# Sort stage of a graph kernel: the payload product changes operand sides and moves to Pool

**Profiler page.** The page is one execution under the profiler, slowest core; times in us unless marked ns, Lnnn a source line. Parts: engine busy times, 40 slices in busy tenths (PEclk is TensorE's granted clock), DMA queues, the critical chain, the costliest instruction groups (busy, mean ns, idle before and its releaser), DMA issues.

```text
span 10194.7 us, 286380 instructions
## 1 busy us (share of the span) xinstructions
PE 8769.5 (86%) x70742; PEld 7213.0 (71%) x70742; DVE 8007.5 (79%) x33402; ACT 7210.5 (71%) x23353; POOL 6840.6 (67%) x7079
## 2 busy tenths in 40 slices
PE   7992777888883899999996899999996899999995
PEld 7981666677672777777774777777774677777774
DVE  8885999999997677777775677777775677777775
ACT  1211999999992777777774777777774687777774
POOL 2332777777772777777774777777774677777774
PEclk9995999999996999999998999999998999999997
DMA  1003444444442555555555555555555555555555
GB/s 34 4 4 58 109 109 108 108 108 108 108 108 56 148 145 146 143 148 144 147 145 93 148 145 146 144 147 144 147 143 95 144 148 145 146 145 145 145 146 95
DMA packets 1107047, 1223.45 MB, mean 120 GB/s; under 512 B 451940, under 2 KB 844410, under 8 KB 1106652
## 3 DMA queue, kind: packets, MB, share of 16 engines
q1 hardware_dynamic: 857232, 749.69, 25.4%
q0 software_dynamic: 229648, 461.78, 20.9%
q10 hardware_dynamic: 20028, 10.07, 0.6%
HBM read 956.69 MB, written 260.45 MB: 119 GB/s over the span
## 4 chain that ended last, share of the span: by engine, by line
PE 44%; DMA 16%; issue 14%; DVE 12%; POOL 10%; ACT 3%; DVEq 1%; SPq 1%; POOLq 0%; ACTq 0%
PE bank L659 35%; DMA agg<-agg_d,arena 12%; POOL agg L630 9%; PE bank L812 3%; PE bank L797 3%; PE bank L765 2%; DVE agg L1287 2%; ACT arena L894 2%; DVE agg L1277 2%; DMA agg<-feat_d,arena 1%; DVE arena L1347 1%; POOL wide L642 1%; ACT arena L933 1%; DVE arena L1267 1%; DMA wide<-type_d 1%
## 5 line engine op out<-in xcount | busy, mean ns | idle before, releaser
L630 POOL DMA_INDIRECT agg<-agg_d,arena x5124 | 4862.5, 949 | 1950.1 <-issue 1407.2
L1347 DVE TENSOR_TENSOR arena<-agg,bank 128x256 f32<-128x256 f32 x2562 | 1078.3, 421 | 1529.8 <-DMA agg<-agg_d,arena 762.7
L630 POOL DMA_INDIRECT agg<-feat_d,arena x1708 | 1624.8, 951 | 561.4 <-issue 456.2
L659 PE MATMUL bank<-arena 128*128 128x129 f32 x10248 | 1826.1, 300 | 119.0 <-ACT arena L933 107.2
L659 PEld LDWEIGHTS bank<-arena 128*128 128x128 f32 x10248 | 1343.7, 191 | 404.9 <-issue 141.6
L659 PE MATMUL bank<-tmp,wide 128*128 128x256 f32 x5124 | 1546.4, 384 | 0.0
L659 PE MATMUL bank<-tmp,kw_s 128*128 128x256 f32 x5124 | 1542.5, 383 | 0.0
L929 ACT ACTIVATE arena<-arena 128x1 f32<-128x1 f32 x2562 | 755.1, 295 | 1022.9 <-DVE arena L1251 973.8
L659 PE MATMUL bank<-emb,arena 64*128 64x128 bf16 x15372 | 1306.3, 219 | 60.3 <-DVE arena L1236 60.3
L924 ACT ACTIVATE arena<-agg,arena 128x256 f32<-128x256 f32 x2562 | 1339.8, 523 | 14.6 <-DVE arena L1340 9.6
L937 ACT ACTIVATE tmp<-bank 128x256 f32<-128x256 f32 x2562 | 985.6, 385 | 393.8 <-PE bank L659 322.1
(11 more groups left out here) (229 smaller groups left out, 15878.0 us busy)
## 6 DMA issues: line engine op xcount, KB each, us to landing
state_d<-arena SPq DMA_DIRECT2D x488, 455.0 KB, 2.8
wide<-key_d SPq DMA_DIRECT2D x488, 448.0 KB
wide<-left_d SPq DMA_DIRECT2D x2562, 64.0 KB
wide<-type_d SPq DMA_DIRECT2D x366, 224.0 KB
agg<-agg_d,arena POOLq DMA_INDIRECT x5124
agg<-feat_d,arena POOLq DMA_INDIRECT x1708
arena<-er_d SPq DMA_DIRECT2D x854, 1.0 KB
agg_d<-agg SPq DMA_DIRECT2D x3, 3136.0 KB, 12.6
```

The source lines that it names most:

```text
L630: nc.gpsimd.indirect_dma_start(out=rows_r[:, k % R, c, 0:width], out_offset=None, in_=table, in_offset=bass.IndirectOffsetOnAxis(ap=peer_r ...
L659: return nc.tensor.matmul(out, lhsT, rhs, start=start, stop=stop)
L1347: V.tensor_tensor(val_r[:, j % R, :, 0:F], rows_r[:, j % R, :, 0:F], bank[0][:, 0:G].rearrange("p (c f) -> p c f", c=2), ALU.mult).then_in ...
```

**Old kernel.**

- median of 3 runs: 10187.37 us (10184.33 to 10189.22)
- profiled execution: 10196.7 us, its span 10194.7 us
- PE / DVE / ACT / POOL busy, share of the span: 86% / 79% / 71% / 67%
- sort by source in the trace: 124 indirect DMAs, from 69.0 to 742.1 us
- 100 to 300 us: PE, DVE, ACT, POOL busy: 200.00, 176.15, 40.67, 71.54 us

**Reference program.**

```python
edge_index = jnp.stack([src, dst])
x = x + _L0_gnn_ref(relu(layernorm(x)), src, dst, W, attn_l, attn_r, bias, gamma, beta)
x = x + _L1_gnn_ref(relu(layernorm(x)), edge_emb, q_w, k_w, edge_index, edge_type, 0)

# in _L1_gnn_ref, head = src:
for _ in range(3):
    h, t = agg[head], agg[tail]
    att = jnp.sum((h @ q_w) * jnp.tanh(rel * t @ k_w), axis=1)
    e = jnp.exp(att - segment_max(att, head)[head])
    w = e / segment_sum(e, head)[head]
    summed = segment_sum(w[:, None] * rel * t, head)
    ...
```

**Modification.** The payload product (`carry`) goes from DVE to Pool, is issued up to two chunks ahead of Pool's DMA, and now signals `carried_made`. In `gather_runs`, `slot_hot` becomes the stationary side and both halves of `carried` together the moving side: 13 matmuls with 98 moving columns in place of 26 with 64. The result has slots on the partitions and blocks along the columns; ACT copies it to SBUF (`summed`), and PE transposes its two halves into bank 7 (`turn_runs`), one chunk later, from where ACT packs the run as before.

```diff
--- before.py
+++ after.py
@@ -219,6 +219,7 @@
         slot_hot = work[:, 2 * SC * NB:2 * SC * NB + 2 * SC * CAP].rearrange("p (a c n) -> p a c n", a=2, c=SC)
         slot = sb("slot", [P, SC])
         carried = agg_flat[:, 0:4 * SC * NB].rearrange("p (a c j n) -> p a c j n", a=2, c=SC, j=2)
+        summed = agg_flat[0:CAP, 4 * SC * NB + 4 * CAP:4 * SC * NB + 4 * CAP + 4 * NB].rearrange("p (a j n) -> p a j n", a=2, j=2)
         runs = agg_flat[0:NB, 4 * SC * NB:4 * SC * NB + 4 * CAP].rearrange("p (a n) -> p a n", a=4).bitcast(I32)
 
         def lane_array(flat, i, dt=F32, odd=0):
@@ -291,6 +292,8 @@
         carried_made = sem("carried_made")
         slots_made = sem("slots_made")
         run_summed = sem("run_summed")
+        sum_copied = sem("sum_copied")
+        run_turned = sem("run_turned")
         run_sized = sem("run_sized")
         run_copied = sem("run_copied")
         blocks_known = sem("blocks_known")
@@ -345,16 +348,17 @@
         pipes_free = sem("pipes_free")
         pipes = []
         for q in ("attn_", "hop_"):
+            signals = (("off_done", "min_in_done", "scores_ready", "relu_done", "neg_done", "min_done", "exp_done",
+                        "probT_ready", "probT_copied", "sum_ready", "acc_done", "fade_done"),
+                       ("off_done", "min_in_done", "scores_ready", "min_done", "exp_done", "probT_ready", "probT_copied", "sum_ready",
+                        "acc_done", "rel_ready", "val_done", "valT_ready", "valT_copied", "right_ready", "right_done",
+                        "fade_done"))[len(pipes)]
             pipes.append({
                 "unit": [sem(f"{q}unit_loaded{i}") for i in range(2)],
                 "block": [sem(f"{q}block_loaded{i}") for i in range(U)],
                 "gathered": [sem(f"{q}gathered{i}") for i in range(R)],
                 "stored": [sem(f"{q}stored{i}") for i in range(2)],
-                **{n: sem(q + n) for n in (
-                    "off_done", "min_in_done", "scores_ready", "relu_done", "neg_done", "min_done", "exp_done",
-                    "probT_ready", "probT_copied", "sum_ready", "acc_done", "rel_ready", "val_done", "valT_ready",
-                    "valT_copied", "right_ready", "right_done",
-                    "fade_done")},
+                **{n: sem(q + n) for n in signals},
             })
         block = ctx.enter_context(nc.Block())
 
@@ -484,7 +488,21 @@
             pool.wait_ge(prefilled, 32)
             pool.wait_ge(packed_stored, 16)
 
+            def carry(n):
+
+                h, c = n % 2, slice(n * SC, (n + 1) * SC)
+                pool.wait_ge(hot_made, n + 1)
+                if n >= 2:
+                    pool.wait_ge(run_summed, n - 1)
+                nc.gpsimd.tensor_tensor(carried[:, h, :, :, :], block_hot[:, h, :, :].rearrange("p c (o n) -> p c o n", o=1).to_broadcast([P, SC, 2, NB]),
+                                        payload[:, c, :].rearrange("p c (j o) -> p c j o", o=1).to_broadcast([P, SC, 2, NB]),
+                                        ALU.mult).then_inc(carried_made, 1)
+
+            carry(0)
+            carry(1)
             for n in range(CHUNKS):
+                if n + 2 < CHUNKS:
+                    carry(n + 2)
                 pool.wait_ge(run_copied, n + 1)
                 pool.wait_ge(run_placed, n + 1)
                 if n > 0:
@@ -682,19 +700,30 @@
 
                 h = n % 2
                 pe.wait_ge(slots_made, n + 1)
+                pe.wait_ge(carried_made, n + 1)
                 if n >= 2:
-                    pe.wait_ge(run_copied, n - 1)
+                    pe.wait_ge(sum_copied, n - 1)
+                for c in range(SC):
+                    last = mm(bank[4 + h][0:CAP, 0:2 * NB], slot_hot[:, h, c, :], carried[:, h, c, :, :].rearrange("p j n -> p (j n)"), c == 0, c == SC - 1)
+                last.then_inc(run_summed, 1)
+
+            def turn_runs(n):
+
+                pe.wait_ge(sum_copied, n + 1)
+                if n >= 1:
+                    pe.wait_ge(run_copied, n)
                 for j in range(2):
-                    for c in range(SC):
-                        last = mm(bank[4 + h][0:NB, j * CAP:(j + 1) * CAP], carried[:, h, c, j, :], slot_hot[:, h, c, :], c == 0, c == SC - 1)
-                last.then_inc(run_summed, 1)
+                    last = nc.tensor.transpose(bank[7][0:NB, j * CAP:(j + 1) * CAP], summed[:, n % 2, j, :], ident[0:CAP, 0:CAP])
+                last.then_inc(run_turned, 1)
 
             pe.wait_ge(consts_made, 1)
-            for n in range(CHUNKS + 1):
+            for n in range(CHUNKS + 2):
                 if n < CHUNKS:
                     rank(n)
-                if n >= 1:
+                if 1 <= n <= CHUNKS:
                     gather_runs(n - 1)
+                if n >= 2:
+                    turn_runs(n - 2)
 
             pe.wait_ge(order_counted, 1)
             mm(bank[3][:, 0:1], ones[:], few[:, 9:10]).then_inc(order_summed, 1)
@@ -848,18 +877,28 @@
 
 
             act.wait_ge(blocks_known, 1)
-            for n in range(CHUNKS):
-                act.wait_ge(run_summed, n + 1)
+            def copy_run(n):
+
+                act.wait_ge(run_turned, n + 1)
                 if n >= 4:
                     act.wait_ge(run_stored, 16 * (n - 3))
                 nc.scalar.copy(runs[:, n % 4, :].bitcast(U16).rearrange("p (s j) -> p j s", j=2),
-                               bank[4 + n % 2][0:NB, 0:2 * CAP].rearrange("p (j s) -> p j s", j=2)).then_inc(run_copied, 1)
+                               bank[7][0:NB, 0:2 * CAP].rearrange("p (j s) -> p j s", j=2)).then_inc(run_copied, 1)
+
+            for n in range(CHUNKS):
+                act.wait_ge(run_summed, n + 1)
+                if n >= 2:
+                    act.wait_ge(run_turned, n - 1)
+                nc.scalar.copy(summed[:, n % 2, :, :].rearrange("p j n -> p (j n)"), bank[4 + n % 2][0:CAP, 0:2 * NB]).then_inc(sum_copied, 1)
+                if n >= 1:
+                    copy_run(n - 1)
                 if n % 2 == 0 and n // 2 < NB:
                     b = n // 2
                     if b > 0:
                         act.wait_ge(signs_done, b)
                     nc.scalar.activation(sign_junk, dst_block, ACT.Sign, bias=half_below[:, b:b + 1],
                                          accum_out=counts[:, b:b + 1]).then_inc(signs_done, 1)
+            copy_run(CHUNKS - 1)
             for o, s in enumerate((0, 1)):
                 act.wait_ge(meta_ready, o + 1)
                 act.dma_start(windows_d[s].rearrange("(a g) -> a g", a=1), plan[s][32:33, :]).then_inc(windows_stored, 16)
@@ -1018,20 +1057,11 @@
                 h, c = n % 2, slice(n * SC, (n + 1) * SC)
                 if n >= 2:
                     dve.wait_ge(run_sized, n - 1)
+                    dve.wait_ge(carried_made, n - 1)
                 V.tensor_tensor(block_hot[:, h, :, :], iota16[:, 0:NB].rearrange("p (o n) -> p o n", o=1).to_broadcast([P, SC, NB]),
                                 src_block[:, c].rearrange("p (c o) -> p c o", o=1).to_broadcast([P, SC, NB]), ALU.is_equal).then_inc(hot_made, 1)
 
-            def carry(n):
-
-                h, c = n % 2, slice(n * SC, (n + 1) * SC)
-                dve.wait_ge(hot_made, n + 1)
-                if n >= 2:
-                    dve.wait_ge(run_summed, n - 1)
-                V.tensor_tensor(carried[:, h, :, :, :], block_hot[:, h, :, :].rearrange("p c (o n) -> p c o n", o=1).to_broadcast([P, SC, 2, NB]),
-                                payload[:, c, :].rearrange("p c (j o) -> p c j o", o=1).to_broadcast([P, SC, 2, NB]), ALU.mult)
-
             spread(0)
-            carry(0)
             for n in range(CHUNKS):
                 h = n % 2
                 dve.wait_ge(ranks_ready, n + 1)
@@ -1048,10 +1078,10 @@
                 V.tensor_copy(run_at[:, h:h + 1], ends[:, n:n + 1])
                 V.tensor_tensor(ends[:, n + 1:n + 2], ends[:, n:n + 1], bank[6][0:NB, 0:1], ALU.add).then_inc(run_placed, 1)
                 dve.wait_ge(sort_step, slot_at)
+                if n >= 2:
+                    dve.wait_ge(run_summed, n - 1)
                 V.tensor_tensor(slot_hot[:, h, :, :], iota16[:].rearrange("p (o n) -> p o n", o=1).to_broadcast([P, SC, CAP]),
                                 slot[:].rearrange("p (c o) -> p c o", o=1).to_broadcast([P, SC, CAP]), ALU.is_equal).then_inc(slots_made, 1)
-                if n + 1 < CHUNKS:
-                    carry(n + 1)
                 dve.wait_ge(run_placed, n + 1)
 
             do(V.tensor_copy(tail_at[:], ends[:, CHUNKS:CHUNKS + 1]))
```

**Outcome.** The kernel now needs 3.1% more time.

The changed kernel takes 10503.84 us (median of 8 runs, 10499.96 to 10508.2) against 10188.25 us before, 1.031 times the time before (95% interval 1.0299 to 1.0321): 316 us slower.

A forecast was written before the change was run, and what follows sets the result against it. It held likelier that DVE's one-hot waits for Pool's product, 6.2 us before PE ranks again, 0.7 more than before; with slack, half a microsecond a chunk, 60 us over 10187, gave 10245 us, range 10120 to 10330.

The forecast's parts named there:

- the work of the fullest engine: Sort by source, unhindered: PE needs 4.7 to 4.9 us a chunk, Pool 5.1; saves 0.4 us a chunk, 10137 us.
- a chain of 6.2 us: Sort, one chunk: turn and copy 0.5, DMA 1.9, Pool's product 3.0, one-hot 0.8 us before PE can rank again.
- The new ACT copy is hidden: Sort, ACT's added copy to SBUF: claimed to add no time to a chunk.
- PE's gain: Sort, PE: payload passes fall from 3.13 to 2.14 us a chunk, two added transposes cost about 0.15 us.
- Pool's product: Sort, payload product on Pool: between one and three times DVE's 1.48 us, 1.5 to 4.4; middle taken, 3.0 us.
- Exclusion between Pool and DVE: Sort: Pool's product and DVE's SBUF one-hots shut each other out; half a microsecond a chunk, 60 us; a little likelier.

**Why the prediction was wrong.**

The prediction was 10245 us, slower, with a range of 10120 to 10330. The kernel took 10503.84 us: the direction was right, the size was wrong, by a mechanism that the prediction did not have.

**The main cause: a ring of one chunk through the run position's two buffers.** PE takes the turn of chunk n-2 only behind the payload matmuls of chunk n-1. These wait for the slot one-hot of n-1; DVE, in its own order, makes that behind the run position of n-1, and may write it only once the DMA of chunk n-3 has landed. So each DMA waits for the landing of the one before it: 2.28 us from a DMA's start to the copy of the run position, 0.19 around the one-hot, 1.82 for it, 2.35 of matmuls, 0.35 to the pack and 0.60 to the next DMA make 7.59 us a chunk, where PE's work had set 5.5. Three runs show it. Four buffers for the run position in the changed kernel gave 10230.13 us in place of 10503.84. The turn issued ahead of those matmuls on PE, and ACT's two copies in the same order, gave 10189.31 without any buffer more. The product back on DVE, with the ring left in, still took 10374.61. In the kernel before, the run was packed right behind its own matmuls, and the same path led through two chunks: DVE waited 10.8 us for landings between 100 and 600 us, against 239.7 us after.

**The step that failed** is the bound of a chunk. The prediction had two: the work of the fullest engine (PE 4.7 to 4.9 us, Pool 5.1), and a chain of 6.2 us through turn, DMA, Pool's product and block one-hot, of which it took half a microsecond over the 5.5 of before. In both, DVE's wait for the landing of an earlier DMA stood at nothing, and "The new ACT copy is hidden" was said of the added step. The runs showed 3.9 us of that wait in every chunk, and the ring of 7.59 us as the bound. The turn's 0.3 us is indeed small; what it did was to move the end of each chunk's chain by one chunk. The prediction counted the turn, the copy and the DMA, but only as the way to Pool's product, and never followed the DMA's landing back to DVE, though the code has that wait.

**PE's gain: right in kind, a little too large.** The prediction had 82 ns for a pass of 98 columns, 2.14 us for the payload matmuls, 0.15 for the turn. With the product on DVE and four run position buffers, PE was full and took 5.01 us a chunk; the payload matmuls filled 2.32 us up to the turn (26 passes of 89 ns), and from the turn to the next ranks it was 0.24 us. That kernel took 10140.26 us, ratio 0.994 (0.9923 to 0.9956) to the 10199.24 us of the kernel before beside it. The exchanged sides are worth some 60 us, once nothing else is in the way: 0.50 us a chunk, where the prediction had 0.6 to 0.8. The 5.51 us that it gave for a chunk before is the distance between two starts of PE's payload matmuls (300.05 and 305.56); the two starts that it named, 302.14 and 307.63, are 5.49 apart, which changes nothing in its sum.

**Pool's product: taken too long, 3.0 us, measured 2.33.** The Trainium skill, "GPSIMD Engine Reference", section 3.1, has an addition of two float32 inputs of 2048 elements on Pool at 1.96 times DVE's time. The trace has 2.33 against 1.48 us for this product, 1.57 times; the measurement decides. The DMA beside it was taken at 1.89 us from the kernel before and measured 0.98 after. It had been slow because DVE's product ran against it: with the product on DVE and two run position buffers the two never met, and it took 0.95 us.

**Exclusion between Pool and DVE: right in kind, and its price depends on what stands around it.** A DVE one-hot that starts during Pool's product ends 0.67 to 0.90 us after the product's end, which is nearly its own undisturbed time of 0.81 or 1.02 us. With the product alone moved to Pool in the kernel before, the time was 10230.37 us, ratio 1.0045 (1.0028 to 1.0061), 0.36 us more a chunk where the prediction said half a microsecond. Part of that may be Pool's program order and not the exclusion: its DMA then starts 2.3 us after the pack, where it had been 0.3, and DVE waits 65.9 us for landings between 100 and 600 us in place of 10.8. With the exchanged sides, the turn and four run position buffers, the product on Pool costs 0.83 us a chunk (5.81 against 4.97), most of it where PE waits for a slot one-hot that lasts up to 3.9 us. The Trainium skill, "SBUF — State Buffer", section "Who interferes with whom", says that a DVE instruction with two SBUF inputs contends with a GpSimd instruction that reads SBUF. The trace agrees with that rule: the slot one-hot has two SBUF inputs and grows from 1.02 to 1.79 us on average in the changed kernel, while DVE's operation with one input in PSUM and one in SBUF, which with four run position buffers runs within Pool's product, keeps its 0.89 us.

**The forecast against the kernel without the ring.** With four run position buffers the changed kernel took 10230.13 us, 15 us from the 10245 forecast. That nearness is in part luck. With the measured times the chain of 6.2 us is 0.5 + 0.98 + 2.33 + 0.8 = 4.6 us, less than PE's own 5.0; the chunk still took 5.81, by waits that the chain does not have.

**The clock, not in the prediction at all.** With PE idle in each chunk, the granted clock of the sort fell from 1.00 to 0.92 on average. One such chunk had payload matmuls of 3.77 us instead of 2.41 and lasted 9.07 us instead of 7.6. There were 46 long ones of 8.9 us on average, which makes 62 us, part of the price of the ring.

**The sum, by chunks.** A chunk took 5.47 us before. The exchanged sides and the turn, without ring and with the product on DVE, bring 4.97 (-61 us over 123 chunks). The product on Pool makes it 5.81 (+102). The ring makes it 8.05 (+276, the clock's part included). Together that is +317 us, against 316 measured. The split between the last two depends on which is added first: with the product on DVE the ring costs 245 us (4.97 to 6.97 us a chunk). It depends on the cure too: with the turn issued first and the product still on Pool, a chunk took 5.47 us and not 5.81.

What stays open: with four run position buffers and the product on Pool the clock was still 0.97 on average in the sort. Of the 102 us that this kernel's sort lies above the one with the product on DVE, 75 are idle time of PE; the other 27 are time in which PE was busy, and how much of them is clock was not separated. Not separated either is how the 0.36 us a chunk of the product on Pool alone divide between exclusion and Pool's program order.

**What to carry to other kernels.**

When a change puts a step in the middle of a pipelined chain, count not only its time but by how many rounds it delays the end of the chain, and follow every wait that guards a small buffer (here 49 numbers) once around, through each engine's own program order: a path that leads back to itself in one round is a floor on the round, however idle the engines are. Two cures were cheap here: issue the late step ahead of the younger one that waits (10189 us), or give the guarded buffer more copies (10230 us). Work moved to Pool also costs time wherever DVE operations with two SBUF inputs meet it: here a one-hot that began during Pool's product ended 0.67 to 0.90 us after it. And it stands in Pool's program order, ahead of a DMA that others wait for.

**What was not expected of the hardware.**

Pool's indirect DMA is itself held up by a DVE operation with two SBUF inputs. It takes 0.95 to 0.98 us alone. With the product on DVE and four run position buffers it was issued at 401.46 us, 0.14 us after DVE's product of 1.48 us had begun, took 2.17 us and ended 0.83 us after the product had. With the product on Pool and four buffers, issued 0.21 us into a slot one-hot of 1.02 us, it took 1.66 us and ended 0.85 us after. The kernel before shows the same:

```profile
303.29 1.49 DVE L1030 TENSOR_TENSOR agg<-arena 128x1274 f32<-128x1274 bf16 x1
...
303.81 1.78 POOL L492 DMA_INDIRECT edges_by_source<-agg,run_at  x1 [3.03 <-ACT agg L855]
```

It ended 0.81 us after DVE's product. That is why its mean was 1.89 us there, and 0.98 us in the changed kernel, where no such operation runs beside it. The other way round the DMA by itself does not slow DVE: block one-hots that began while it ran took 0.80 to 0.84 us, as elsewhere.

Which of the two waits goes by more than who came first. With the turn issued first, a slot one-hot began 0.18 us ahead of Pool's product and kept its 1.03 us, and the product took 3.03 us in place of 2.33. With four run position buffers, a slot one-hot that began 0.54 us ahead of the product, but while Pool's indirect DMA was running, took 3.76 us and ended 0.89 us after it. Why it lost its turn no run here shows.
